# Graph layer on one core: the two scans of VectorE stand ahead of the three fold operations instead of behind them

**Trace summary.** How to read it: one execution, slowest core, us unless ns; L and a number is a source line. 1 busy time by engine, 2 the same in 40 slices (tenths; PEclk the granted TensorE clock), 3 DMA queues, 4 the chain that set the end, 5 groups by cost and what they waited for, 6 DMA issues and landing times. The chain is left out here.

```text
span 877.3 us, 31721 instructions
## 1 busy us (share of the span) xinstructions
PE 759.8 (87%) x9961; PEld 561.8 (64%) x9962; DVE 790.0 (90%) x1346; ACT 693.9 (79%) x1669; POOL 497.0 (57%) x472
## 2 busy tenths in 40 slices
PE   1457778999999999999999999999999999999874
PEld 1244446776667776667676767676767676777763
DVE  8897457999999999999999999999999999999853
ACT  0044445899999999999999999999999999999765
POOL 7966644645765675575566557557655755740000
PEclk9997668999999999999999999999999999999997
DMA  2243455688888878888887888889888888987452
GB/s 60 70 124 100 115 135 138 153 185 185 201 183 165 203 178 194 184 183 181 182 202 181 187 187 177 185 177 205 181 175 189 185 186 182 200 172 142 92 109 53
DMA packets 290132, 142.27 MB, mean 162 GB/s; under 512 B 267807, under 2 KB 267935, under 8 KB 290083
## 3 DMA queue, kind: packets, MB, share of 16 engines
q1 hardware_dynamic: 222820, 103.15, 52.3%
q0 software_dynamic: 16464, 25.72, 13.8%
q10 hardware_dynamic: 50800, 12.80, 6.5%
HBM read 114.67 MB, written 26.89 MB: 161 GB/s over the span
## 5 line engine op out<-in xcount | busy, mean ns | idle before, releaser
L498 POOL DMA_INDIRECT XA<-in_x,idx x392 | 446.8, 1140 | 241.4 <-DMA idx<-in_src 129.0
L890 PE MATMUL pT<-RM,MM 128*64 128x192 f32 x1568 | 207.8, 345 | 0.0
L890 PE MATMUL pT<-RF,MU 128*64 128x192 f32 x1568 | 201.9, 337 | 0.0
L890 PEld LDWEIGHTS pT<-RM,MM 128*64 128x64 f32 x1568 | 108.7, 143 | 87.5 <-issue 73.5
L926 PE MATMUL pY<-WN,shared 128*64 128x64 f32 x3136 | 112.9, 225 | 46.8 <-ACT shared L1013 46.7
L926 PEld LDWEIGHTS pY<-WN,shared 128*64 128x64 f32 x3136 | 99.4, 138 | 60.7 <-ACT shared L1013 60.7
L934 PE MATMUL pQ<-XT,QW 128*128 128x512 f32 x196 | 118.2, 687 | 21.5 <-DVE MM L794 21.5
L890 PEld LDWEIGHTS pT<-RF,MU 128*64 128x64 f32 x1568 | 116.8, 142 | 17.8
L794 DVE TENSOR_TENSOR_SCAN MM<-EM,MM,pQ 128x512 f32<-128x512 bf16 x98 | 122.6, 1251 | 1.3 <-ACT SQ L960 1.1
L799 DVE TENSOR_TENSOR_SCAN SS<-EM,SS,SQ 128x512 f32<-128x512 bf16 x98 | 123.2, 1257 | 0.0
L903 PE MATMUL pN<-ident,shared_x 128*128 128x128 f32 x784 | 108.0, 281 | 4.4 <-DVE shared_x L805 4.4
(11 more groups left out here) (212 smaller groups left out, 1000.9 us busy)
## 6 DMA issues: line engine op xcount, KB each, us to landing
EM<-mask_scratch SPq DMA_DIRECT2D x98, 512.0 KB
win_all<-row_scratch SPq DMA_DIRECT2D x784, 29.8 KB, 3.3
row_scratch<-R SPq DMA_DIRECT2D x98, 136.0 KB
XT<-in_edge_attr POOLq DMA_DIRECT2D x49, 256.0 KB, 4.4
shared_x<-in_x SPq DMA_DIRECT2D x48, 256.0 KB
out<-shared ACTq DMA_DIRECT2D x48, 256.0 KB
XA<-in_x,idx POOLq DMA_INDIRECT x392
idx<-in_src SPq DMA_DIRECT2D x25, 8.0 KB, 1.9
```

The source lines that it names most:

```text
L498: pool.indirect_dma_start(out=XA[t.slot][:, k, :], out_offset=None, in_=x[:, :], in_offset=bass.IndirectOffsetOnAxis(ap=idx[:, t.slot, k:k ...
L890: mm(T[at:at + HALF, k, 0:3 * F], of[t.slot][:, k * P + at:k * P + at + HALF], w[:, :, :].rearrange("p a b -> p (a b)"), start=(k % (K // ...
```

**Timings so far.**

| | us |
|---|---|
| median of 3 runs (lowest, highest) | 873.06 (869.39, 873.74) |
| the profiled execution's own time | 879.23 |
| its span in the profile | 877.3 |
| TensorE matmuls busy | 759.8 (87%) |
| VectorE busy | 790.0 (90%) |
| ScalarE busy | 693.9 (79%) |
| GpSimd busy | 497.0 (57%) |

**Task.**

```python
e = edge_attr @ W_e + b_e
m = concatenate([x[dst], x[src], e]) @ W_pre + b_pre
mean, var = segment_sum(m, dst) / degc, segment_sum(m * m, dst) / degc - mean ** 2
std = sqrt(relu(var) + EPS)
mx, mn = segment_max(m, dst), segment_min(m, dst)      # 0 where there is no edge
aggr = concatenate([mean, std, mx, mn])
out = concatenate([aggr, aggr * (log_deg / avg_log), aggr * (avg_log / log_deg)])
out = concatenate([x, out]) @ W_post + b_post
return layernorm(x + out @ W_lin + b_lin)
```

**Patch.** In VectorE's turn the two scans (groups of turn i minus 2) move from behind the reciprocal to right behind the one-hot. The fold of the edge product and the reciprocal now follow them. Each operation keeps its waits, and no other engine's program changes.

```diff
                         V.scalar_tensor_tensor(OH[t.slot], ...).then_inc(oh_done, 1)
+                    t = i.back(LAG_SCAN)
+                    before = t.back(1)
+                    if t.within(NG):
+                        after(dve, masks_in, t, 16)
+                        after(dve, sq_done, t)
+                        after(dve, t_done, t.back(SLOTS))
+                        after(dve, maxes_done, before)
+                        V.tensor_tensor_scan(MM[t.slot][:, :], EMB[t.slot][:, :, 3], pQ[:, :], MM[before.slot][:, G - 1:G],
+                                             ALU.min, ALU.max).then_inc(maxes_done, 1)
+                    if t.within(NG):
+                        after(dve, sq_done, t)
+                        after(dve, sums_done, before)
+                        V.tensor_tensor_scan(SS[t.slot][:, :], EMB[t.slot][:, :, 2], SQ[t.slot][:, :], SS[before.slot][:, G - 1:G],
+                                             ALU.mult, ALU.add).then_inc(sums_done, 1)
                     c = i.back(LAG_TT)
                     ...  (Z, Z2, R)
                         V.reciprocal(rsd[t.slot][:, :], sd[t.slot][:, :]).then_inc(rsd_done, 1)
-                    t = i.back(LAG_SCAN)
-                    ...  (the same two scans)
                     x = i.back(LAG_XS)
```

**Estimate beforehand.** VectorE and TensorE nearly full, tied by a 7.69 us loop; cutting it leaves about 7.5 and 7.65 us a turn. Saving 4 to 8 us over 98 groups, less new waits, gave 868.5 us, 8 in 10 between 860 and 881.

**Outcome.** The edit saved 2.7% of the run time.

| | before | after |
|---|---|---|
| median (lowest, highest), us | 872.74 (869.39, 873.74), 4 runs | 849.37 (847.66, 851.64), 4 runs |
| ratio, 95% interval | | 0.9727 [0.9689, 0.9766] |
| the profiled execution's own time, us | 879.23 | 847.66 |
| its span, us | 877.3 | 846.0 |
| TensorE matmuls busy, us | 759.8 | 740.0 |

The kernel is 2.7% faster, 23.4 us by the medians. VectorE's busy time is the same within 2 us. TensorE makes the same 9961 matmuls in 20 us less of busy time, so some of them ran at a higher clock.

The account below looks back on a forecast made before the run.

Parts of the forecast that it names:

- The loop: Full pipeline: query product, edge product, fold, reciprocal, max scan, next query product; 7.69 us round, no slack at its end.
- The failed step: Whole kernel: 0.04 to 0.09 us less a turn, some 4 to 8 us over 98 groups, less a little for new waits.
- TensorE's work and its wait for ScalarE: TensorE, full pipeline: about 7.65 us a turn left after the change, including about 0.45 us of waiting the change does not touch.
- The fold's wait goes: VectorE in front of the fold: it stops waiting for the edge product, estimated 0.1 to 0.2 us a turn.
- VectorE would run ahead until its reciprocal meets ScalarE's scaling: Reciprocal moves 2.4 us later; VectorE runs ahead of ScalarE by this much once, then both meet there each turn.
- The feared other side: Reciprocal and scaling never settle; ScalarE scales late, its copies reach TensorE late, 0.3 us a turn lost, about 900 us.

**Why the prediction was wrong.**

The forecast was 868.5 us, a gain of about 4.5 us, from 860 to 881 us; 849.37 us were measured, a gain of 23.4 us. The direction was right, the range missed.

- **The loop: rightly named; that it bounds every full turn, not borne out.** The forecast named the loop in which the query product waits for the max scan, which stands behind the fold, which waits for the edge product, which follows the query product, and said that the change takes the fold out of it. With the max scan alone moved ahead of the fold the kernel took 849.38 us, the same as with both scans; with the sum scan alone moved it took 877.38 us against 873.73. So the place of the max scan is the whole cause, and while the pipeline fills (the filling turns), TensorE's waits show the loop itself: 17.7 us for the max scan in seven turns. For the full pipeline the forecast read "no slack" off a single round of 7.69 us. From 300 to 780 us the query product started 0.05 us after the max scan's end in one turn of four, and 0.26 to 0.37 us after it in the other three; it had other work of its own right before it, and no wait for the scan is listed in that stretch. By which wait the earlier max scan shortened the full turns was not shown.
- **The failed step: 0.04 to 0.09 us less a turn, times 98 groups, for 4 to 8 us in all.** The size of the term was right for a full turn: it fell from 7.73 to 7.66 us, and with the new order in all turns but the first 20 the kernel was 7.1 us faster. But the forecast took the turn of the full pipeline for all 98 groups. While the pipeline fills, the later stages have nothing to do yet, so the engines' work is far below 7.7 us a turn and the loop alone sets the pace. There the cut takes several microseconds off each turn: steps between max scans fell from about 10.24 us to between 5.3 and 6.0 us for groups 5 to 8. With the new order in the first 20 turns only, the kernel took 858.0 us against 873.76: 15.8 us of the 23.4.
- **TensorE's work and its wait for ScalarE put at about 7.65 us a turn: this does not follow from the rows.** 451.87 us of work and 28.1 us of waiting for ScalarE make all 480 us of the 62 turns, 7.74 us a turn, and the wait was taken as untouched; by these rows nothing was to gain. What fell is that wait, from 0.45 to 0.40 us a turn, with 0.02 us of busy time. That the term had the right size is therefore partly luck. How the place of the scan reaches TensorE's wait for ScalarE stays open; a wait of ScalarE for VectorE's variance, 0.32 us in one turn of four, went with the change and is of the right size (0.08 us a turn).
- **What was not seen: the clock.** The loop left TensorE idle for 2.0 to 2.6 us in front of seven query products of the filling turns, and six of the seven ran at a granted clock of 0.50 (1.2 GHz of 2.4). With two throw-away products put into that gap in seven turns, the order of before untouched, the kernel took 861.12 us, 12.6 us less, and those turns took 7.22 us. The new order gained 15.8 us in these turns, so the larger part of what they had lost was the half clock. This had been in sight: between 100 and 200 us the profile of before gives the clock as 0.86 and TensorE as only 87% busy. The Trainium skill describes this pattern in "TensorE: Matmul & The Clock Gate", section "HAM oscillation — how this bites in real kernels": a matmul kernel that computes for less time than it then waits for data falls back to the lower clock and starts the next round cold, in every round. The trace shows the same pattern: 0.50 from 95.05 to 101.10 us, up to 0.98, and 0.50 again at 105.29 after 2.6 idle us. It differs in two points: TensorE worked here for 7.6 us of each 10.24 us turn, far longer than it waited, and one of the seven products kept the full clock.
- **The fold's wait goes: right, and small.** VectorE's idle time in front of the fold in the full pipeline was 3.6 us in 62 turns (0.06 us a turn, where 0.1 to 0.2 were forecast) and is 0.0. In the filling turns it was 28.3 us (66 to 155 us), but shortening it is no gain by itself: the sum scan moved alone halved it to 14.6 us, took it away entirely in the full pipeline, and that kernel was 3.7 us slower.
- **VectorE would run ahead until its reciprocal meets ScalarE's scaling: borne out.** The reciprocal ends at 507.73 and the scaling starts at 507.82. The feared other side, ScalarE's copies late for TensorE and 0.3 us a turn lost, did not come: TensorE's wait for them went from 0.45 to 0.40 us a turn.
- **What the cut did not give.** Once the loop was gone, the first windows of rows read back from DRAM came next: VectorE's one-hot waited 6.66 us for them at group 9, a turn of 12.72 us. It gave back 2.5 us of the 24.1 us lead that the traces show at group 8. The one-hot of that turn, after the change:

```profile
112.36 0.75 DVE L764 SCALAR_TENSOR_TENSOR shared<-win_all,group_base_c,node_iota 128x512 f32<-128x512 f32 x1 [6.66 <-DMA win_all<-row_scratch]
```

The main cause of the measured outcome, outright: the max scan stood behind the fold of the same turn's edge product; in the filling turns this loop made turns of about 10.2 us, 7.2 us for the loop at full clock and 3.0 us for the half clock that its idle gap brought, and ending it there was worth 15.8 us of the 23.4. The shorter turns of the full pipeline, with the new order in them alone, were worth 7.1 us.

**What to carry to other kernels.**

In a software pipeline, read the filling turns by themselves: a loop between two engines that is just hidden by a full turn's work sets the pace of every turn in which that work is missing. Where a single buffer ties one engine's next operation to another's, put the operation that frees the buffer first in its engine's order, ahead of everything that waits for the result of the first engine. And price TensorE's idle gaps with the clock of what follows them: compare the granted clock before and after a gap, and the duration of the same matmul at both levels.

**What the hardware showed that was not expected.**

A gap of only 2.6 us of TensorE, repeated each turn, was mostly enough to bring the clock back to 0.50, but not always. In the traces of three kernels with the old order in these turns (the kernel before, the one with the new order only in later turns, the one with the sum scan moved alone) 17 query products stand behind a gap of 2.62 us. Fourteen of them took 2.04 or 2.05 us and three took 1.10. With the gap cut to 0.81 us by added products the clock stayed up (0.98 over the filling turns).

The length of a filling turn went with the clock. In the kernel before, five in a row took 10.24 or 10.25 us (granted clock 0.67 in the turn from 93.63 us), and the one from 74.17 to 83.28 us took 9.11 us (0.81). With the old order in the first 20 turns and the new one only later, the same program up to there, two took 8.98 and 8.96 us (0.81 in both) and the next three 10.2 (0.67 in all three). The step to group 10, whose query product ran at full clock there (1.10 us) and at half clock in the kernel before (2.05 us), took 7.28 us against 10.24. This put group 10 at 139.02 us against 144.84 in the trace of before. The difference of 5.8 us is of the size of two others: the spread of the kernel before, 866.03 to 877.6 us over 13 runs, and the surplus of its profiled execution over its median. In those 13 runs the four fastest (866.0 to 870.1 us) have the highest mean granted clocks, 0.973 to 0.979, and the other nine have 0.960 to 0.972. The clock and the time go together there; what makes a run fall one way or the other was not tested.
